# Sixteen attention groups: scores behind the last exponential, output transposes one body later, probability copies one head at a time

### What does this kernel compute?

```python
x1 = layernorm(x + gnn_lstm(x))                     # per token, over 128 features
q, k, v = split(x1 @ W)                             # 4 heads of 32
s = einsum('bhid,bhjd->bhij', q, k) / sqrt(32) + mask
out = einsum('bhij,bhjd->bhid', softmax(s), v)
y = layernorm(x1 + out)
```

### Which lines change?

TensorE's order in a body is new: the outputs are turned two groups late at the head of the body, v is projected straight behind k, the values product comes after the first probability transposes, and only masks stand between the last exponential and the scores. ScalarE copies the transposed probabilities by head (four copies of 128x512 for two of 128x1024). k moves to the token bank and v gets a third buffer. VectorE scales two groups late, and also adds x1 and normalises for the last two groups (before, for the last one). GpSimd's order and the store follow.

```diff
         X1T_BANK = {0: TOKEN_BANK, 1: PT_BANK[0]}
+        K_BANK = {0: VALUE_BANK}
 
...
         def attention_schedule(body):
...
+
+        def by_vector(g):
+
+            return g >= GROUPS - 2
 
...
             def body(g, q):
                 load_again(g + FIRST + 1)
-                store(g - 2, q)
+                store(g - 3, (q + 1) % 2)
 
             attention_schedule(body)
+            store(GROUPS - 1, 1)
             for q in range(2):
...
             def add_x1(g, q):
-
-                if not exists(g) or g == GROUPS - 1:
+                if not exists(g) or by_vector(g):
                     return
...
             def norm2(g, q):
-                if not exists(g) or g == GROUPS - 1:
+                if not exists(g) or by_vector(g):
                     return
...
             def body(g, q):
                 r = (q + 1) % 2
-                gather_state(g + 5, r)
+                add_x1(g - 2, q)
+                norm2(g - 3, r)
                 rstd_1(g + 3, r)
                 rstd_2(g - 2, q)
-                add_x1(g - 1, r)
-                norm2(g - 2, q)
+                gather_state(g + 5, r)
 
...
                 pe.wait_ge(x1T_done, g + 1)
-                reach(pe, v_done, g)
-                pe.matmul(bank[:, VALUE_BANK, :], wqkv[:, DIM:2 * DIM], x1T[q][:], start=True, stop=True).then_inc(k_mm, 1)
+                if g > 0:
+
+                    pe.wait_ge(y_done, min(g + FIRST, GROUPS))
+                pe.matmul(bank[:, K_BANK.get(g, TOKEN_BANK), :], wqkv[:, DIM:2 * DIM], x1T[q][:],
+                          start=True, stop=True).then_inc(k_mm, 1)
 
             def piece_q(g, q):
...
                 if g > 0:
-                    pe.wait_ge(y_done, min(g + FIRST, GROUPS))
+                    pe.wait_ge(k_done, g + 1)
                 pe.matmul(bank[:, TOKEN_BANK, :], wqkv[:, 0:DIM], x1T[q][:], start=True, stop=True).then_inc(q_mm, 1)
...
             def piece_v(g, q):
...
                     return
-                pe.wait_ge(k_done, g + 1)
-                reach(pe, scaled_done, g - 1)
+                if g == 0:
+                    pe.wait_ge(k_done, 1)
+                else:
+                    pe.wait_ge(v_done, g)
+                reach(pe, scaled_done, g - 2)
                 for b in range(GB):
...
                     pe.wait_ge(y_done, 3)
-                reach(pe, pT_done, 2 * g + h // 2)
+                reach(pe, pT_done, g * HEADS + h - 1)
                 for b in range(GB):
...
             def body(g, q):
                 r = (q + 1) % 2
+                turn_outputs(g - 2, q)
                 piece_k(g + 1, r)
+                piece_v(g + 1, r)
+                masks(g + 1, 0)
                 piece_q(g + 1, r)
-                masks(g + 1, 0)
+                turn_probs(g, 0)
                 values(g - 1, r)
-                turn_probs(g, 0)
                 turn_probs(g, 1)
...
                 turn_x1(g + 2, q)
-                turn_outputs(g - 1, r)
+                turn_probs(g, 2)
                 masks(g + 1, 2)
-                piece_v(g + 1, r)
                 masks(g + 1, 3)
                 scores(g + 1, r)
-                turn_probs(g, 2)
+                turn_states(g + 4, q)
                 turn_probs(g, 3)
-                turn_states(g + 4, q)
 
...
                 act.wait_ge(v_mm, g + 1)
-                reach(act, pv_mm, g - 1)
-                act.copy(v[q][:], bank[:, VALUE_BANK, :].rearrange("t (b d) -> t b d", b=GB)).then_inc(v_done, 1)
+                reach(act, pv_mm, g - 2)
+                act.copy(v[g % 3][:], bank[:, VALUE_BANK, :].rearrange("t (b d) -> t b d", b=GB)).then_inc(v_done, 1)
 
...
 
-            def copy_pT(g, pair):
-                if not exists(g):
-                    return
-                act.wait_ge(pT_mm, g * HEADS + 2 * pair + 2)
+            def copy_pT(g, h):
+                if not exists(g):
+                    return
+                act.wait_ge(pT_mm, g * HEADS + h + 1)
                 reach(act, pv_mm, g)
-                act.copy(probsT[:, 2 * pair:2 * pair + 2, :], bank[:, PT_BANK[0]:PT_BANK[1] + 1, :]).then_inc(pT_done, 1)
+                act.copy(probsT[:, h, :], bank[:, PT_BANK[h % 2], :]).then_inc(pT_done, 1)
 
...
             def body(g, q):
...
                 exponentials(g, q, 0)
-                copy_pT(g - 1, 1)
+                copy_pT(g - 1, 3)
                 exponentials(g, q, 1)
+                copy_v(g + 1, r)
+                exponentials(g, q, 2)
+                copy_pT(g, 0)
+                exponentials(g, q, 3)
+                copy_x1T(g + 2, q)
+                copy_pT(g, 1)
+                copy_pT(g, 2)
                 copy_oT(g - 1, r)
-                exponentials(g, q, 2)
-                exponentials(g, q, 3)
-                copy_pT(g, 0)
-                copy_x1T(g + 2, q)
-                copy_v(g + 1, r)
 
...
                 reach(dve, s_mm, g - 1)
-                dve.tensor_copy(keys[q][:], bank[:, VALUE_BANK, :]).then_inc(k_done, 1)
+                dve.tensor_copy(keys[q][:], bank[:, K_BANK.get(g, TOKEN_BANK), :]).then_inc(k_done, 1)
 
...
                                   rden[q][:].to_broadcast([P, GB * HEADS, HEAD_DIM]), ALU.mult).then_inc(scaled_done, 1)
-                if g == GROUPS - 1:
+                if by_vector(g):
                     dve.wait_ge(scaled_done, g + 1)
...
             def last_norm2(g, q):
-                if g != GROUPS - 1:
+                if not exists(g) or not by_vector(g):
                     return
...
             def body(g, q):
...
                 residual1(g + 3, r)
+                scale(g - 2, q)
                 maximum(g, 1)
                 copy_k(g + 1, r)
-                copy_q(g + 1, r)
                 maximum(g, 2)
                 maximum(g, 3)
+                copy_q(g + 1, r)
                 stats_1(g + 3, r)
                 mean_var_1(g + 3, r)
-                scale(g - 1, r)
                 stats_2(g - 2, q)
                 mean_var_2(g - 2, q)
+                reciprocal(g, q)
                 norm1(g + 3, r)
-                reciprocal(g, q)
+                last_norm2(g - 2, q)
                 maximum(g + 1, 0)
-                last_norm2(g - 2, q)
 
```

More of the change, by code:

```diff
@@ L167, in build @@
         keys = [sb(ctx, f"keys{q}", [P, GB * STEPS]) for q in range(2)]
-        v = [sb(ctx, f"v{q}", [P, GB, DIM]) for q in range(2)]
+        v = [sb(ctx, f"v{q}", [P, GB, DIM]) for q in range(3)]
         probs = [sb(ctx, f"probs{h}", [P, GB, STEPS]) for h in range(HEADS)]
@@ L745, in values @@
                     return
-                pe.wait_ge(pT_done, 2 * g + 2)
-                pe.wait_ge(v_done, g + 1)
-                pe.wait_ge(k_done, min(g + 3, GROUPS))
+                pe.wait_ge(pT_done, (g + 1) * HEADS)
+                pe.wait_ge(v_done, min(g + 3, GROUPS))
                 if g + 2 >= GROUPS:
-                    pe.wait_ge(v_done, GROUPS)
                     reach(pe, scaled_done, g)
@@ L754, in values @@
                     for h in range(HEADS):
-                        mm = pe.matmul(bank[head(h), VALUE_BANK, batch(b)], v[q][:, b, head(h)], probsT[:, h, batch(b)],
+                        mm = pe.matmul(bank[head(h), VALUE_BANK, batch(b)], v[g % 3][:, b, head(h)], probsT[:, h, batch(b)],
                                        start=True, stop=True)
```

### Where does the old version spend its time?

The page is one execution under the profiler, slowest core; times in us unless marked ns, Lnnn a source line. Parts: engine busy times, 40 slices in busy tenths (PEclk is TensorE's granted clock), DMA queues, the critical chain, the costliest instruction groups (busy, mean ns, idle before and its releaser), DMA issues.

```text
span 510.4 us, 9567 instructions
## 1 busy us (share of the span) xinstructions
PE 466.7 (91%) x3268; PEld 373.4 (73%) x3268; DVE 365.5 (72%) x774; ACT 367.9 (72%) x966; POOL 230.3 (45%) x255
## 2 busy tenths in 40 slices
PE   5899999989999999999999997789999999998860
PEld 5789899867778899998888785556676667676550
DVE  1667877887677787777656666678888888886613
ACT  2588888886768667666666644399988998999860
POOL 0013443453445435243421442423678877855754
PEclk9989999999999999999999998999999999999955
DMA  7301111100000000000000000000111121120002
GB/s 202 109 21 57 45 41 41 43 0 1 0 1 1 1 1 0 2 0 1 0 1 1 1 21 21 22 21 22 41 46 42 51 76 44 43 64 23 22 24 59
DMA packets 28393, 15.49 MB, mean 30 GB/s; under 512 B 928, under 2 KB 27840, under 8 KB 28352
## 3 DMA queue, kind: packets, MB, share of 16 engines
q1 hardware_dynamic: 28000, 14.81, 10.3%
q10 hardware_dynamic: 352, 0.15, 0.1%
HBM read 10.76 MB, written 4.19 MB: 29 GB/s over the span
## 4 chain that ended last, share of the span: by engine, by line
PE 75%; DVE 11%; ACT 6%; POOL 3%; issue 3%; DMA 1%; SPq 0%; POOLq 0%; DVEq 0%; ACTq 0%
PE bank L533 14%; PE bank L534 14%; PE bank L535 14%; PE bank L740 6%; PE bank L726 4%; PE bank L701 3%; PE bank L755 3%; PE bank L564 3%; PE bank L693 2%; PE bank L554 2%; PE bank L544 2%; ACT probs L929 2%; PE bank L715 2%; PE bank L686 2%; DVE z L1152 2%
## 5 line engine op out<-in xcount | busy, mean ns | idle before, releaser
L895 ACT ACTIVATE gate<-bank,gate_bias 128x512 f32<-128x512 f32 (+1 forms) x182 | 112.6, 666 | 13.0 <-PE bank L535 11.9
L929 ACT ACTIVATE probs<-bank,neg_max 128x128 f32<-128x128 f32 x256 | 91.1, 391 | 13.4 <-DVE neg_max L1077 13.2
L898 ACT ACTIVATE cell_tanh<-cell 128x512 f32<-128x512 f32 (+1 forms) x50 | 30.6, 613 | 68.3 <-DVE cell L1060 62.0
L533 PE MATMUL bank<-state_hi,wih_lo 128*128 128x512 f32 (+1 forms) x182 | 71.3, 392 | 0.0
L534 PE MATMUL bank<-state_lo,wih_hi 128*128 128x512 f32 (+1 forms) x182 | 71.1, 391 | 0.0
L535 PE MATMUL bank<-state_hi,wih_hi 128*128 128x512 f32 (+1 forms) x182 | 71.1, 391 | 0.0
L446 POOL TENSOR_TENSOR cell<-gate,cell 128x512 f32<-128x512 f32 (+1 forms) x32 | 43.0, 1345 | 61.4 <-ACT gate L895 61.2
L929 ACT ACTIVATION_READ_ACCUMULATOR probs<-bank,neg_max 128x1 f32 x256 | 58.7, 229 | 0.0
L533 PE MATMUL bank<-hid_hi,whh_lo 128*128 128x512 f32 (+1 forms) x128 | 49.2, 384 | 0.2 <-DVE hid_lo L1071 0.2
L534 PE MATMUL bank<-hid_lo,whh_hi 128*128 128x512 f32 (+1 forms) x128 | 49.1, 384 | 0.0
L535 PE MATMUL bank<-hid_hi,whh_hi 128*128 128x512 f32 (+1 forms) x128 | 48.8, 381 | 0.0
(11 more groups left out here) (116 smaller groups left out, 1088.3 us busy)
## 6 DMA issues: line engine op xcount, KB each, us to landing
xr<-in_x SPq DMA_DIRECT2D x32, 256.0 KB, 2.9
out_dram<-res SPq DMA_DIRECT2D x16, 256.0 KB, 2.4
state<-in_L_gnn_Whh SPq DMA_DIRECT2D x1, 768.0 KB, 10.6
wqkv<-in_L_gnn_W SPq DMA_DIRECT2D x1, 192.0 KB, 6.7
wg<-in_L_gnn_Wg ACTq DMA_DIRECT2D x2, 64.0 KB, 2.6
bg_rows<-in_L_gnn_bg SPq DMA_DIRECT2D x2, 64.0 KB, 4.7
adj_nat<-in_adj SPq DMA_DIRECT2D x1, 64.0 KB, 2.0
b_raw<-in_L_gnn_bih ACTq DMA_DIRECT2D x1, 8.0 KB, 3.5
```

The lines of the kernel that those rows point to most:

```text
L533: pe.matmul(out_bank, lo, x_hi, start=first, stop=False)
L895: act.activation(columns(gate[j.turn][k], p), columns(bank[:, j.banks + k, :], p), GATE_FUNCTION[k], bias=gate_bias[:, 4 * (p - 1) + k:4 * ...
L898: act.activation(columns(cell_tanh[j.turn], p), columns(cell[j.side], p), ACT.Tanh).then_inc(tanh_done, 1)
L929: e = act.activation(probs[h][:, b, :], bank[:, S_BANK[h], batch(b)], ACT.Exp, bias=neg_max[:, h, b:b + 1], accum_out=den[q][:, b * HEADS ...
```

### How long did it take before?

| quantity | value |
|---|---|
| median of 3 runs | 510.24 us (510.01 to 511.81) |
| the profiled execution: its own time | 512.17 us |
| the profiled execution: span of its records | 510.4 us |
| TensorE busy | 466.7 us, 91% of the span |
| TensorE's share of the chain that ended last | 75% |
| ScalarE busy | 367.9 us, 72% |
| VectorE busy | 365.5 us, 72% |
| GpSimd busy | 230.3 us, 45% |

### Did it help?

New time over old: 0.984, so faster.

The changed kernel takes 502.59 us (median, 502.19 to 504.36) beside 511.02 us (510.01 to 512.84) for the kernel before on the same chip. The ratio is 0.984, with a 95% interval of 0.981 to 0.987. The profiled executions span 502.6 and 510.4 us, so the traces hold 7.8 us of difference.

What follows compares the result with a forecast made beforehand. Bodies were taken as bound by a loop over value bank and scores, with TensorE waiting for VectorE's scale. Eleven bodies give 3.3 us and the end 4.6 us, together 7.9 us, so 502.3 us, range 498 to 507.5.

Steps and rivals of the forecast that it cites:

- The end: After the last bodies: finishing the last group but one on VectorE saves 5.8 us, less 1.2 us, so 4.6 us.
- TensorE's wait for VectorE's scale ahead of v: Steady bodies: TensorE waits for the scale before projecting v (0.83 us), ahead of the scores; the change takes this out.
- How far a body could fall: Steady attention bodies: from 10.04 to 9.75 us, 0.3 us less, 3.3 us in eleven; no reordering far below about 9.4.
- ScalarE's gap before the next group's exponentials: Steady bodies: the 0.91 us idle does not close, as mask, scores and maximum remain; four copies fill most of it.
- The copies by head: Steady bodies: splitting the pair's 1.06 us copy adds perhaps 0.15 us to ScalarE's body.
- VectorE getting tight: Steady bodies: VectorE becomes tight too, with reciprocal and norm waiting for the last exponential; no separate size given.
- The price of 1.2 us: At the end: outputs turned and scaled just ahead of the last values product take 1.2 us off the 5.8 us.
- finishing the group on VectorE: At the end: last group but one finished on VectorE during the last values product, removing 5.8 us before deductions.
- strongest way to be wrong: Steady bodies: shared token bank and VectorE's order delay maxima, 0.6 us each, 6.6 in eleven, 512.2 us; slower: chance 0.08.

### Why was the prediction right?

The kernel became 8.4 us faster (511.02 to 502.59 us), and two causes of about equal size made it so. The steady bodies of the attention fell from 10.05 to 9.68 us, 4.38 us in twelve, because the wait for the scale of the outputs and the projection of v behind it no longer stand ahead of the scores; only a mask stands between the last exponential and them. The end, from the last group's first exponential on, fell from 27.44 to 22.60 us, 4.84 us, because the statistics of the last group but one no longer run behind the last group's scale, with GpSimd's norm after them. A first body that became 1.31 us longer gave part of this back.

**What bound the bodies.** The prediction named TensorE's wait for VectorE's scale ahead of v. That was right: with half of the scale taken off the value bank in the kernel before, v started 0.26 us nearer to the scale's start and each body fell by 0.27 us, to 9.78 us. The idle time on ScalarE (0.91 us) fell by 0.27 us too, although nothing was changed there, so it was no bound of its own. That is 0.27 us of the 0.37 us that the change gave a body; the rest was not tried alone. The traces close the sum, though. From the end of a group's last exponential to the scores it was 0.90 us (430.73 to 431.63) with v in between, and it is 0.46 us (429.44 to 429.90) with the mask alone: 0.44 us less. The stretch of the exponentials grew by 0.08 us (7.18 to 7.26), and from the scores to the next group's exponentials it stayed at 1.97 us. The trace of the kernel before shows v starting 0.14 us after the scale's end in the steady body at 430 us, and much the same in the others. The Trainium skill, in "PSUM — Partial Sum Buffer", section "PSUM bank collisions raise a hardware error", says why a kernel has to order the two: engines must not use one bank on the same partitions at a time, and the hardware does not arbitrate. By that rule, a bank with four writers and as many readers is a queue; this trace agrees in so far as k, values, outputs and v took turns on the one bank.

**How far a body could fall.** The prediction said 9.75 us, 0.3 us less, in eleven bodies: 3.3 us. Measured were 9.68 us, 0.365 us less, in twelve: 4.38 us. The mechanism was right and the term was a quarter too small, two thirds of that by the size of a body's gain and one third by the count. The prediction also held that ScalarE's gap before the next group's exponentials would not close, and it did not: 0.40 us stay. The new bound was shown by one mask of 0.22 us written twice: behind the last exponential it made a body 0.21 us longer, in the middle of the body 0.00 us. The bound has moved from a wait on a bank to the loop from last exponential to mask, scores, maximum and next exponential.

**The copies by head.** Forecast were 0.15 us more of ScalarE in a body; one whole body gives 9.24 instead of 9.09 us, so 0.15 us. It costs little because two of the four copies, and that of the outputs, lie in the time in which ScalarE has to wait for the scores; the stretch of the exponentials grew by only 0.08 us.

**VectorE getting tight.** This was the way in which the kernel would have become slower, by 0.6 us a body. It did not come in the steady bodies: the first maximum starts 0.07 us after the scores' end (431.07 to 431.14), and VectorE idles 0.39 us before it, since the norm in front of it is done by then. It is close, though: the second head's maximum ends at 433.86 us, and ScalarE, free of its copy at the same time, starts that head's exponentials at 433.89. In the first body, told below, VectorE did hold up a maximum.

**The end.** The prediction took off 5.8 us, in which the chain behind the last group's scale serves the last group but one, and put back 1.2 us for outputs that are now turned and scaled just ahead of the last values product: 4.6 us in all. Measured were 4.84 us, and that the sum is so near is in part luck. Behind the last scale only 4.39 us were saved (12.45 to 8.06 us): the last group's own statistics and mean, 1.25 us, had run beside GpSimd's power of the other group (500.48 to 501.73 us), and stand in the chain now. The price of 1.2 us came: the last values product starts 1.31 us behind the last copy of probabilities, held by the turn of the outputs and VectorE's scale; before, it started 0.06 us behind it. A second price stood in no term: the norm of the last group but one, now on VectorE, holds the last scale for 0.62 us after its outputs are turned; before it was 0.05 us. Two gains that stood in no term either outweigh both prices. The last group's exponentials take 0.43 us less (6.54 to 6.11 us from the start of the first to that of the last), since ScalarE no longer copies outputs between them. And from the start of the last exponential to the end of the last copy of probabilities it is 2.76 us, not 4.59, since the last turn and copy are those of one head (a copy of 0.59 us), not of two (1.01 us); part of this may be TensorE's clock, which fell later. So from the last group's first exponential to its scale it is 14.54 us, 0.45 us less than before (14.99).

**Which part of the end did it.** The prediction said that finishing the group on VectorE gives the gain. The order on VectorE gives most of it without that: in the kernel before, with nothing changed but the statistics of the last group but one taken ahead of the last scale, the end fell by 3.44 us (509.01 us beside 512.72). In the changed kernel with that group given back to GpSimd, the end grew by 1.69 us, as GpSimd's 3.18 us norm held up the last power by about 1.7 us. The two add up to 5.1 us, a little more than the 4.84 us, so neither is a share of the whole by itself. The faster engine without the new order was not tried.

**What was missed.** The first body became longer, from 8.35 to 9.66 us: 1.31 us that stand in no term. Half of it, 0.67 us, lies ahead of the scores, which start 7.05 us behind the first exponential instead of 6.38. In the changed kernel k of group 1 waits 1.51 us for the residual, which shares the token bank with it now, and starts at 335.78 us; before, k had the value bank, ran at 333.95 us, and only q waited for the residual, 0.37 us. The other half, 0.64 us, lies behind the scores: VectorE is in its norm of x1 (1.86 us from 342.23), and the first maximum starts 0.72 us after the scores' end, where it had started after 0.07 us. So what the prediction named as its strongest way to be wrong, waits at the token bank and maxima delayed by VectorE's longer order, did come, but in one body and not in eleven. The traces show these waits; they were not tried alone. The 1.31 us cancelled the 1.08 us by which the bodies were underrated, which is one reason, and luck, why 502.3 us came out so close.

### What carries over to other kernels?

When two engines take turns on one bank, look for the pair whose wait stands in the loop that repeats, and put independent work between them; then ask what loop binds next, since the gain ends there (here 0.37 us of the 0.83 us between the scale's start and v). At the end of a pipeline look at engines with a fixed order for work of an earlier group that stands in front of the last one: one swap of VectorE's order in the last bodies was worth 3.4 us, where giving the same work back to the slower engine, behind that order, cost 1.7 us. A change of place can be told from a change of work by writing the same small instruction twice, once inside the supposed loop and once outside.

### What did the runs show of the hardware that was not expected?

At the end TensorE's granted clock fell to its lower level (1.2 of 2.4 GHz). In the kernel before it was 0.99 of full speed from 482.96 to 487.00 us and 0.50 in the next 3 us; TensorE had idled 2.23 us ahead of the values product at 485.42 us. In the changed kernel it was 1.00 from 480 to 487 us and 0.57 from there to 490.18; TensorE had idled 1.31 and 1.26 us ahead of the transposes at 485.41 and 487.30 us. The same values product of the kernel before took 1.08 us at 485.42 us and 1.94 us at 494.15 us. The changed kernel pays this too (1.93 us at 490.18 us), so that piece holds no gain of clock. The transposes just ahead of it may hold some (1.94 us for two heads before, 0.95 us for one after); how much was not tried.

Idle time alone does not tell when the clock falls. With the fourth head's mask written twice, TensorE idled nearly the same ahead of the same transposes (1.30 and 1.25 us), and in that profiled execution the clock stayed at 1.00 to the last values product, which took 1.08 us. From the last group's first exponential to its scale it was then 14.04 us instead of 14.54. And it can rise again within the end: with only VectorE's order changed at the end of the kernel before, it was 0.52 from 487 to 490 us, 1.00 from 490 to 493, after TensorE had idled 1.73 us, and 0.54 from 493 to 497. What decides this stays open.
